# Dummy TensorE products in the slots ahead of the first transposed scores

## What was changed

A table gives the number of dummy products for each slot from -12 to -3 (2 for slots -12 to -6, 5 for slots -5 and -4, 1 for slot -3), and the slot makes them into the bank `ps_o[0]`, behind the row scores and ahead of the group averages, the values and the keys and queries of the slot.

```diff
 WARM_UP = (4, (1, 2))
+WARM_SLOTS = {s: 2 if s < -5 else 5 if s < -3 else 1 for s in range(-12, -2)}
 WARM_LAST = (1, 1, 1, 2)
...
                 if r == MAX_AT and live(i + 1) and i + 1 > 0:
                     max_rows_product(i + 1, s)
+                keep_warm(WARM_SLOTS.get(s, 0), ps_o[0])
                 if LAST_STAGES.get(s, 2) < 2:
                     pe.wait_ge(s_lo, jobs_until(8))
                     group_average(2, LAST_STAGES[s], TABLES[2])
```

## What the kernel has to compute

```python
# layer 0
x = x + attention(_gn(x), w_in, b_in, w_out, b_out)
#   q = xt @ wq.T + bq ; k, v from the neighbours' images, in the same way
#   scores = einsum('btqhd,btkhd->bthqk', qh, kh) / sqrt(dh) + key_bias
#   out = einsum('bthqk,btkhd->btqhd', softmax(scores), vh) @ w_out.T + b_out
# layer 1
x = x + sweeps(_gn(x), w_down, w_up, w_right, w_left)
#   each sweep: new = cur + relu(conv1d(prev, w)), 15 steps along H or W
```

## Where the time went without the edit

| | |
|---|---|
| time, median of 3 | 418.64 us (417.99 to 418.91) |
| profiled execution, its own time | 416.97 us |
| its span, slowest core (core 3) | 415.2 us |
| spans of the 8 cores | 413.5 to 415.2 us |
| mean granted TensorE clock of the 8 cores | 0.975 to 0.984 |
| TensorE busy | 391.7 us, 94% |
| VectorE busy | 309.6 us, 75% |
| ScalarE busy | 155.4 us, 37% |
| GpSimd busy | 187.6 us, 45% |
| share of TensorE in the chain that ended last | 79% |

### Profiler output for the unedited kernel

The page is one execution under the profiler, slowest core; times in us unless marked ns, Lnnn a source line. Parts: engine busy times, 40 slices in busy tenths (PEclk is TensorE's granted clock), DMA queues, the critical chain, the costliest instruction groups (busy, mean ns, idle before and its releaser), DMA issues.

```text
span 415.2 us, 13028 instructions; the slowest of 8 cores (413.5 to 415.2 us)
## 1 busy us (share of the span) xinstructions
PE 391.7 (94%) x5480; PEld 311.7 (75%) x5480; DVE 309.6 (75%) x874; ACT 155.4 (37%) x325; POOL 187.6 (45%) x166
## 2 busy tenths in 40 slices
PE   8976879999999999999999998999999989999997
PEld 3555666776777777767777663889999989999996
DVE  3989375868977977878888996666666666666675
ACT  1863345755655665656545586600000000000000
POOL 8400027886789899859959101022211101114332
PEclk9998569999999999999999999999999999999999
DMA  7348791341242331231210001300000000000111
GB/s 192 127 126 241 187 225 54 90 127 41 90 111 59 90 103 40 66 102 41 65 40 2 2 2 24 151 4 3 4 4 2 3 4 3 2 4 3 44 54 75
DMA packets 14341, 27.04 MB, mean 65 GB/s; under 512 B 1690, under 2 KB 10090, under 8 KB 14154
## 3 DMA queue, kind: packets, MB, share of 16 engines
q1 hardware_dynamic: 14246, 26.19, 21.6%
q10 hardware_dynamic: 36, 0.02, 0.0%
HBM read 16.78 MB, written 9.31 MB: 63 GB/s over the span
## 4 chain that ended last, share of the span: by engine, by line
PE 79%; DVE 15%; issue 3%; ACT 2%; DVEq 0%; ACTq 0%
PE ps_t L1220 14%; PE ps_t L1017 11%; PE ps_m L1220 11%; PE ps_o L1220 10%; PE ps_m L1003 10%; PE ps_o L1145 9%; DVE row_max L805 5%; PE ps_o L1042 2%; PE ps_o L1049 2%; PE ps_o L1162 2%; DVE sums L518 1%; DVE parts L822 1%; DVE stats L799 1%; DVE recip L882 1%; PE ps_k L1077 1%
## 5 line engine op out<-in xcount | busy, mean ns | idle before, releaser
L805 DVE TENSOR_REDUCE row_max<-ps_m 128x1 f32<-128x512 f32 x208 | 123.1, 636 | 40.6 <-PE ps_m L1003 40.3
L706 ACT ACTIVATE probs<-ps_t 128x512 f32<-128x512 f32 x177 | 96.6, 595 | 65.9 <-PE ps_t L1017 65.6
L518 POOL TENSOR_TENSOR sums<-probs 128x1024 f32<-128x1024 f32 x23 | 54.6, 2376 | 88.2 <-ACT probs L706 88.2
L1003 PE MATMUL ps_m<-kstack,qstack 96*128 96x256 f32 x384 | 85.2, 303 | 3.4 <-DVE row_max L805 3.4
L518 POOL TENSOR_TENSOR sums<-sums,probs 128x1024 f32<-128x1024 f32 x36 | 85.5, 2376 | 6.2 <-ACT probs L706 1.4
L1017 PE MATMUL ps_t<-qstack,kstack 98*128 98x256 f32 x354 | 80.3, 310 | 4.2 <-DVE norm L794 2.5
L1017 PEld LDWEIGHTS ps_t<-qstack,kstack 98*128 98x128 f32 x354 | 55.7, 194 | 23.9 <-issue 15.5
L1003 PEld LDWEIGHTS ps_m<-kstack,qstack 96*128 96x128 f32 x384 | 63.0, 199 | 7.9 <-DVE row_max L805 5.4
L612 POOL COPY state<-before 128x104 f32<-128x104 f32 x44 | 12.1, 274 | 104.9 <-DVE before L967 104.9
L1145 PE MATMUL ps_o<-probs,v 128*32 128x256 f32 x768 | 52.2, 388 | 0.0
L1220 PE MATMUL ps_o<-before,w_pairs 128*64 128x91 f32 x960 | 47.7, 241 | 0.0
(11 more groups left out here) (144 smaller groups left out, 464.9 us busy)
## 6 DMA issues: line engine op xcount, KB each, us to landing
parts_of_k_and_q<-parts SPq DMA_DIRECT2D x29, 256.0 KB, 3.2
kstack<-parts_of_k_and_q SPq DMA_DIRECT2D x17, 256.0 KB, 3.6
qstack<-parts_of_k_and_q SPq DMA_DIRECT2D x12, 256.0 KB, 3.1
kstack<-parts_of_k_and_q SPq DMA_DIRECT2D x17, 128.0 KB, 3.5
x_all<-x_dram SPq DMA_DIRECT2D x4, 512.0 KB, 8.0
w_later<-sweep_dram SPq DMA_DIRECT2D x1, 1728.0 KB, 8.0
qstack<-parts_of_k_and_q SPq DMA_DIRECT2D x12, 128.0 KB, 2.8
out_dram<-out_cols SPq DMA_DIRECT2D x3, 416.0 KB, 2.4
```

What stands on the lines that cost most here:

```text
L518: engine.tensor_tensor(sums[:, place, :], first, probs[:, tile % P_RING, :], ALU.add).then_inc(s_add[adder], 1)
L706: nc.scalar.activation(probs[:, n % P_RING, 512 * half:512 * half + 512], score_bank(2 * n + half)[0][:, :], ACT.Exp, scale=SCALE).then_in ...
L805: vec.tensor_reduce(row_max[:, p % 2, w, half:half + 1], ps_m[m % M_RING][:, 0:n * L], AX.X, ALU.max).then_inc(s_mr, 1)
L1003: last = mm(ps_m[m % M_RING][:, L * k:L * k + L], qstack[0:PARTS, p % Q_RING, h, 128 * qt:128 * qt + 128], kstack[0:PARTS, PLACE[j], h, :] ...
```

## Expected

VectorE bounds the first part until the dummies make TensorE the limit; TensorE bounds the kernel behind it. The terms 21 - 8.5 - 6.5 = +6 us led to 424.3 us, range 420.8 to 427.5.

## On the chip

New time over old: 1.0185, so slower.

| | before | after |
|---|---|---|
| time, median of 5 runs each | 417.99 us | 426.23 us |
| ratio, 95% interval | | 1.0185 (1.0165 to 1.0206) |
| span of the slowest core | 415.2 us (core 3) | 424.4 us (core 7) |
| spans of the 8 cores | 413.5 to 415.2 us | 422.6 to 424.4 us |
| mean granted TensorE clock | 0.975 to 0.984 | 0.992 to 0.996 |

The kernel is slower by 1.85% (7.7 us by the ratio, 8.2 by the medians), although the clock's share at full speed has grown. One disturbed run of the changed kernel, 448.26 us, is left out of the ratio; the median of its other four runs is 425.87 us.

The account below looks back on a forecast made before the run.

Parts of the forecast that it names:

- fourteen dummies, 12 us, meet a stretch of about 12 us: First slots: fourteen dummies cost 12 us where TensorE is already about two thirds full, so TensorE becomes the limit there.
- a dummy costs 0.84 us and 25 of them 21 us: Slots -12 to -3: each added dummy product costs 0.84 us at full clock, 25 cost 21 us of TensorE.
- 8.5 us of idle time: Idle time filled: 3.5 us in first slots, 3 ahead of the first group average, 2 between the two averages.
- the clock gives about 4 us ahead of the first scores: From 40.77 us to the end of the product at 50.29: about 8.8 us of half-speed products would save about 4.
- the first scores come some 8 us late: VectorE's statistics, the norm tables and the first scores at 55.95 us all come some 8 us later.
- the last gain: After 55.95 us, first scores run at half speed for some 7 us; full clock there would save another 2.5 us.
- the faster clock then wins back 2 to 3 us: After the some 8 us delay of the first scores, the faster clock was to recover 2 to 3 us.
- The predicted sum of +6 us: Whole change: 21 us of dummies, less 8.5 of idle time filled, less 6.5 from the clock, gives +6 us.
- the remainder of the kernel passes the delay on unchanged: Behind the first scores and the clock's gain there, TensorE bounds the kernel, so the rest stays.

## Looking back

### Why the kernel became slower, and where the prediction was right and wrong

The main cause is the 14 dummy products in the seven earliest slots. With them alone, and none ahead of the group averages, the kernel took 426.23 us against 417.65, as much as the whole change in its own comparison (426.23 against 417.99; ratios 1.0205 and 1.0185, with overlapping intervals). With the other eleven alone it took 417.92 us, no difference. With one product instead of two in each of the seven slots it took 420.92. From the row scores of slot -12 to those of slot -5 the kernel before took 11.2 us, bound by VectorE's row maxima and statistics, and TensorE had 7.4 us of own work in them, so 3.8 us were idle. Fourteen dummies take 12.0 us, 8.2 more than that, and the seven slots now take 19.5 us. With the fourteen alone the first transposed scores came 7.8 us later than before (counted from the same product at the start of the slots). TensorE executes its products in order, so a dummy isn't passed by real work that becomes ready: the sum that the first group average waits for was made by 49.7 us, and the average stood at 50.90, behind the last dummy. VectorE, which had been the limit, then waited for row scores, and all that hangs on the last of them (maxima, statistics, group averages, norm tables) moved back with them.

Step by step, on the slowest core of each kernel:

- That fourteen dummies, 12 us, meet a stretch of about 12 us that TensorE already fills to two thirds, so that TensorE becomes the limit there, was right: its own work was 7.4 us of 11.2.
- That a dummy costs 0.84 us and 25 of them 21 us was right: 0.86 and 21.5 us. The Trainium skill, in "FP8 and Floating Point Precision", section "TensorE Precision Notes", counts four passes through the array for true FP32; an estimate from it and the full clock of 2.4 GHz is 4 x 512 columns / 2.4 = 0.853 us, and the trace agrees with 0.86.
- That they would fill 8.5 us of idle time was right. From the same point near the start of the slots (the product that waits for VectorE's `parts`, at 24.94 us before and 25.74 after) to the first scores the kernel takes 31.01 us before and 39.31 after, 8.3 more. The 21.5 us, less 8.3, less the clock's 4.2 below, leave 9.0 us filled. The single waits of the kernel before come to much the same: 3.8 us in the first seven slots, 3.1 ahead of the first group average, and 1.6 to 2.0 ahead of the second.
- That the clock gives about 4 us ahead of the first scores was right. The work from the first group average to the row scores behind it shrinks from 3.33 to 1.88 us, that from the second average to the last row scores from 5.48 to 2.70 without the dummy in it: 1.45 + 2.78 = 4.2 us.
- That the first scores come some 8 us late was right: 8.3. Over the eight cores it is 8.3 to 9.0: counted from the same product they took 30.3 to 31.0 us before and 39.3 on every core after.
- Wrong was the last gain: that "the faster clock then wins back 2 to 3 us" behind the first scores, booked at 2.5 us of the 6.5. It measured nothing: the stretch from the first transposed scores to the same line after the first value products took 6.86 us before and 7.03 after (5.8 to 7.1 and 5.9 to 7.0 over the eight cores). The dummies end in slot -3, and behind them TensorE still waits 2.14 us for VectorE's norm tables; from 65 to 70 us the granted clock was 0.50, that is 1.2 GHz, as it had been in the same slots of the kernel before. With two more dummies in just that wait the clock stayed at 1.00 there, the stretch took 4.64 us, 2.2 less than before the change, and the kernel 423.67 us instead of 426.23 (ratio 1.0146 instead of 1.0185). So the size of the gain (2.5) was about sound, but the change as written doesn't earn it. The predicted sum of +6 us without that gain is +8.5, where +7.7 to +8.2 were measured; with the two products added +6.0 were measured (423.67 - 417.65). The prediction of 424.3 us was low by 1.9, and this term is larger than that.

The clock came back while TensorE was at work. On core 0 of the changed kernel the granted clock was 0.59 and then 0.56 from 66 to 70 us, with TensorE busy throughout, and 1.00 from 70 to 72. The Trainium skill, in "TensorE: Matmul & The Clock Gate", section "What's actually happening", says of the clock that "the default state is throttled, and activity releases the throttle". The trace agrees on the release. It doesn't show a throttled default at the start of the span: there the granted clock was 1.00 from 0 to 1 us, before TensorE's first product at 1.46. In this change the activity was bought with TensorE's own time, in slots that had none to spare.

That the remainder of the kernel passes the delay on unchanged was right as well: the first scores were 8.3 us late, and the kernel took 7.7 to 8.2 us longer.

### What to carry to other kernels

On an engine that executes in order, dummy products that keep the clock up are free only where they fit into a wait; what overruns it has to come back from the faster clock. So count them wait by wait (slot by slot), not by the engine's mean clock. Put them directly ahead of the instruction that waits, and cover the last wait before the work that is meant to run fast. The eleven products around the group averages overran their waits by 2.0 us, got that back, and stopped one wait too early: they earned nothing. Two more in that last wait earned 1.6 to 2.6 us. Those thirteen alone, without the fourteen of the earliest slots, were not run; from the 417.92 us of the eleven less that gain I estimate 415.3 to 416.3 us for them, against 417.65 without any. When an engine off the limit is given more work, check by how much it lies under the limit in each slot (here 1.7 us of dummies a slot against 0.5, which is 3.8 us idle over seven), because past that point every bit of it is on the path.

### What the runs showed of the hardware that was not expected

A short wait was enough for the clock to fall. On core 7 of the changed kernel TensorE ran without a pause from 25.7 to 61.9 us, then had 0.28 and 2.14 us of idle time, and the clock was at 0.50 by 66 us. With two more dummies ahead of the first transposed scores, which cut the second wait to 0.43 us, the clock stayed up on all eight cores. When it falls differs from core to core with the same instructions: on cores 4 and 6 the windows show 0.88 and 0.92 already from 62 to 64 us, on cores 1, 2, 3 and 7 0.58 to 0.78 from 64 to 66. On cores 0, 1 and 5 the first scores still ran at the full clock (0.47 us for the first product, against 0.76 on core 7), and it fell while TensorE was busy with them, on core 1 1.1 to 1.2 us after their start and on the other two later. The windows of core 0 (stretch, us, busy of PE, PEld, DVE, ACT and POOL with counts, PEclk, DMA share, GB/s):

```profile
62.00:64.00 2.00, 0.12 (x2) 0.00 (x0) 1.86 (x7) 0.00 (x0) 0.00 (x0) 1.00 0.60 186
64.00:66.00 2.00, 1.73 (x12) 1.58 (x13) 1.11 (x3) 1.22 (x3) 0.00 (x0) 1.00 1.10 210
66.00:68.00 2.00, 2.00 (x12) 1.82 (x11) 1.59 (x4) 1.61 (x4) 0.73 (x1) 0.59 1.13 224
68.00:70.00 2.00, 2.00 (x20) 1.06 (x19) 1.32 (x2) 0.71 (x2) 1.86 (x2) 0.56 1.03 219
70.00:72.00 2.00, 1.93 (x20) 1.57 (x13) 1.03 (x2) 1.10 (x3) 2.00 (x1) 1.00 0.98 221
```

On core 0, as on core 5, the half clock also lasted shorter: cores 0 and 5, with a mean clock of 0.996, have spans of 422.6 and 422.7 us, the six others, at 0.992, 423.4 to 424.4.

With the clock up, the cores also agree with each other: with those two more dummies the stretch behind the first scores took 4.6 us on each core, where it took 5.8 to 7.1 in the kernel before. And eight cores at work together kept the full clock: the mean granted clock was 0.999 to 1.000 on every core, over spans of 420.9 to 421.9 us.
